# An attention and mixture-of-experts block: another order at the end of the attention, and gathers that read the token list where it lies

## The edit

The last two calls of `step` become a `tail` of their own on each engine, with a for batch 7 and r for batch 6. The denominators of batch 7 are made by token (`den_by_token`, 128 tokens by 16 heads in four tiles), inverted from PSUM, widened by ACT to one number per channel, transposed by PE and copied by ACT to where `normalise` reads; its transfers through HBM go. The projections of batch 7 go into `ring[0]` and no longer into `o_bank`; its numerators wait for `normalise` of the tile before (oT_on), no longer for the residual. Batch 6's routing moves on DVE behind the whole attention of batch 7. Batch 7's LayerNorm, transposes, h2T and logits go by tile, the first three tiles and then the fourth, in banks and buffers that are free by then. On SP the weights of experts 0 and 1 are asked for after the last scores, and the gate part of batch 7's rows is written on its own semaphore. The first four gathers read `tok_i` directly; each gathered tile has its own semaphore, and `turn_rows` transposes tile by tile. In many places a helper `wait` that skips values up to zero becomes a plain `wait_ge` with the same value; those lines are left out here.

```diff
+def is_last(b):
+
+    return bool(b) and isinstance(b.n, int) and b.n == BATCH - 1
...
     step(None, batch(last - 1, 1), batch(last - 1, 0), batch(last - 2, 1))
-    step(None, None, batch(last - 1, 1), batch(last - 1, 0))
-    step(None, None, None, batch(last - 1, 1))
+    tail(batch(last - 1, 1), batch(last - 1, 0))
...
+        rden_tok = sb("rden_tok", [P, TILES, HEADS])
...
+        xhat_end = q_exp[:, :, :].rearrange("p k i -> p (k i)").rearrange("p (t d) -> p t d", d=D)
+        h2T_end = kcum
+        rden_wide = xn
...
+        END_LOGITS = quad[:, 3, 2 * P:2 * P + TILES * EXPERTS]
+
+        def logit_bank(b):
+
+            return END_LOGITS if is_last(b) else ring[1] if in_tail(b) else LOGIT_BANK
+
+        def x1_bank(b):
+
+            return ring[0] if is_last(b) else o_bank
+
+        def in_tail(b):
+
+            return isinstance(b.n, int) and b.n >= BATCH - 2
...
-        gathered = [sem(f"gathered{q}") for q in range(2)]
+        gathered = [[sem(f"gathered{q}_{t}") for t in range(SLOT_TILES)] for q in range(2)]
...
-                if not attend and route:
-
-                    wait(sp, S["sc_on"], TILES * 2 * BATCH)
-                    load_expert(0, 0)
-                    load_expert(1, 1)
-                if front:
+                if front and not is_last(front):
...
+            def tail(a, r):
+                load_mod(a)
+
+                sp.wait_ge(S["x1_on"], TILES * (r.n + 1))
+                sp.dma_start(out_tiles[r.n], x1[r.p][:, :, :]).then_inc(x1_out[r.p], 16)
+
+                wait(sp, S["sc_on"], TILES * 2 * BATCH)
+                load_expert(0, 0)
+                load_expert(1, 1)
+
+                sp.wait_ge(mod_in[a.p], 16 * (a.h + 1))
+                rows_gate_end(a)
+
+                sp.wait_ge(S["row_on"], 2 * (r.n + 1))
+                rows_h(r)
+                rows_gate(r)
+
+                sp.wait_ge(S["x1_on"], TILES * (a.n + 1))
+                sp.dma_start(out_tiles[a.n], x1[a.p][:, :, :]).then_inc(x1_out[a.p], 16)
+
+                sp.wait_ge(S["row_on"], 2 * (a.n + 1))
+                rows_h(a)
...
+            def norm2_tiles(b, at, before):
+
+                hold(gp, S["mean2"], TILES * b.n + at.stop)
...
+            def tail(a, r):
+                x_and_bias(a)
+                norm2(r)
+                gate_weights(a)
+                row_h(r, xhat)
+                norm2_tiles(a, slice(0, TILES - 1), 4 * a.n)
+                norm2_tiles(a, slice(TILES - 1, TILES), 4 * a.n + 4)
+                row_h(a, xhat_end)
...
-                gp.tensor_copy(list_in[q][:, :], tok_i[:, 0, bass.ds(SLOT_TILES * e, SLOT_TILES)])\
-                    .then_inc(S["list_ld"], 1)
-                hold(gp, S["list_ld"], e + 1)
+                if isinstance(e, int):
+                    tokens = tok_i[:, 0, SLOT_TILES * e:SLOT_TILES * (e + 1)]
+                else:
+                    tokens = list_in[q][:, :]
+                    gp.tensor_copy(tokens, tok_i[:, 0, bass.ds(SLOT_TILES * e, SLOT_TILES)])\
+                        .then_inc(S["list_ld"], 1)
...
-                        in_offset=bass.IndirectOffsetOnAxis(ap=list_in[q][:, t:t + 1], axis=0),
-                        bounds_check=TOKENS - 1, oob_is_err=False).then_inc(gathered[q], 16)
...
                     front_kt(front, 0)
-                    front_den(front)
+                    if not is_last(front):
+                        front_den(front)
                     front_kt(front, 1)
+                    if is_last(front):
+                        widen_rden()
                     spread_q(front)
                 if early:
...
+            def widen_rden():
+                wait(act, rden_tok_on, 1)
+                act.activation(rden_wide[:, :, :].rearrange("p t (h d) -> p t h d", d=HD),
+                               rden_tok[:, :, :].unsqueeze(3).to_broadcast([P, TILES, HEADS, HD]), ACT.Copy)                    .then_inc(rden_wide_on, 1)
+
+            def rden_rows_of(b):
+                for k in range(KH):
+                    act.wait_ge(rden_turned, k + 1)
+                    act.activation(rden[b.p][:, k, :], ring[k][:, :], ACT.Copy).then_inc(rden_all, 1)
+
+            def route_h_tile(b, t):
+                act.wait_ge(S["rh_mm"], KH * b.n + t + 1)
+                for k in range(KH):
+                    act.activation(h2T_end[:, k, tok(t)], quad[:, t, tok(k)], ACT.Identity,
+                                   bias=mod_T[:, 2, k, b.n:b.n + 1],
+                                   scale=mod_T[:, 3, k, b.n:b.n + 1]).then_inc(S["h2T_on"], 1)
+
+            def tail(a, r):
+                rden_rows_of(a)
+                normalise_x1(r)
+                route_h(r)
+                route_e(r)
+                act.wait_ge(S["rstd2_on"], 4 * (a.n + 1))
+                x1_tiles(a, xhat_end, range(TILES - 1))
+                for t in range(TILES - 1):
+                    route_h_tile(a, t)
+                act.wait_ge(S["rstd2_on"], 4 * (a.n + 2))
+                x1_tiles(a, xhat_end, range(TILES - 1, TILES))
+                route_h_tile(a, TILES - 1)
+                route_e(a)
...
+                elif is_last(b):
+                    wait(pe, rden_tok_on, 1)
...
+            def den_by_token(b):
...
+                for t in range(TILES):
+                    for k in range(KH):
+                        last = mm(DEN_BANK[:, t * HEADS:(t + 1) * HEADS], qk[:, k, tok(t)], head_sum[:, k, :],
+                                  start=(k == 0), stop=(k == KH - 1))
+                last.then_inc(S["den_mm"], 1)
+
+            def turn_rden(b):
+
+                wait(pe, S["k_tok_on"], 2 * BATCH)
+                wait(pe, S["lists_on"], BATCH - 2)
+                wait(pe, rden_wide_on, 1)
+                for k in range(KH):
+                    for t in range(TILES):
+                        last = nc.tensor.transpose(ring[k][:, tok(t)], rden_wide[:, t, k * P:(k + 1) * P],
+                                                   ident[:, :])
+                    last.then_inc(rden_turned, 1)
...
+                pe.wait_ge(S["masked"], 2 * (TILES * b.n + t + 1))
+                if is_last(b) and t > 0:
+                    wait(pe, S["oT_on"], TILES * b.n + t)
+                else:
+                    wait(pe, S["x1_on"], TILES * b.n + t)
...
             def out_project(b, t):
...
+                pe.wait_ge(S["oT_on"], TILES * b.n + t + 1)
+                pe.wait_ge(S["wog_on"], KH * (b.n + 1))
+                if is_last(b):
+                    wait(pe, S["x1_on"], TILES * b.n + t)
+                    wait(pe, rden_all, KH)
+                for k in range(KH):
+                    last = mm(x1_bank(b)[:, 0:D], oT[t % 2][:, k, :], wog[:, k, :], start=(k == 0),
                               stop=(k == KH - 1))
                 last.then_inc(S["wo_mm"], 1)
...
+            def turn_tile(b, t):
+                if t == 0:
+                    wait(pe, S["masked"], 2 * TILES * BATCH)
+                pe.wait_ge(S["xhat_on"], TILES * b.n + t + 1)
+                for k in range(KH):
+                    last = nc.tensor.transpose(quad[:, t, tok(k)], xhat_end[:, t, k * P:(k + 1) * P], ident[:, :])
+                last.then_inc(S["rh_mm"], 1)
+
+            def logits_tile(b, t):
+                pe.wait_ge(S["h2T_on"], KH * b.n + KH * (t + 1))
+                for k in range(KH):
+                    last = mm(END_LOGITS[:, t * EXPERTS:(t + 1) * EXPERTS], h2T_end[:, k, tok(t)],
+                              emb_sb[:, k, :], start=(k == 0), stop=(k == KH - 1))
+                if t == TILES - 1:
+                    last.then_inc(S["lg_mm"], 1)
...
+                else:
+                    wait(pe, S["lists_on"], b.n)
+                    pe.wait_ge(S["logits_on"], b.n + 1)
...
+            def tail(a, r):
+                scores(a, 0)
+                turn_rden(a)
+                out_project(r, 3)
+                update_state(a, 0)
+                scores(a, 1)
+                update_state(a, 1)
+                numerator(a, 0)
+                scores(a, 2)
+                numerator(a, 1)
+                out_project(a, 0)
+                update_state(a, 2)
+                scores(a, 3)
+                numerator(a, 2)
+                out_project(a, 1)
+                route_h(r, 1, None)
+                numerator(a, 3)
+                route_h(r, 0, None)
+                out_project(a, 2)
+                route_logits(r)
+                out_project(a, 3)
+                route_counts(r, None)
+                for t in range(TILES - 1):
+                    turn_tile(a, t)
+                for t in range(TILES - 1):
+                    logits_tile(a, t)
+                route_lists(r)
+                turn_tile(a, TILES - 1)
+                logits_tile(a, TILES - 1)
+                route_counts(a, None)
+                route_lists(a)
...
-                wait(pe, gathered[q], SLOT_TILES * loads_of(e, q))
-                for k in range(KH):
-
```

(56 more changed lines are left out.)

268 lines of the change are left out of this document (145 added, 123 removed).

## What the kernel has to compute

```
h = layernorm(x) * (1 + ca) + sa
q, k = elu(h Wq + bq) + 1, elu(h Wk + bk) + 1 ;  v = h Wv + bv      # 16 heads of 16
num = causal(q k^T) v + q S          # chunks of 128 tokens, state S summed over the chunks before
den = sum(q * cumsum(k))             # one number per token and head
x = x + ga * ((num / den) Wo + bo)
h = layernorm(x) * (1 + cb) + sb
weights = softmax of the two largest of h . expert_embeddings
each expert keeps its first 512 tokens in order of token number (cumsum over all tokens)
out = relu(h[index] W1) W2 * weight ;  x = x + gb * scatter_add(out, index)
```

## The kernel as it stood

| | us |
|---|---|
| median of three runs (lowest to highest) | 513.25 (510.47 to 516.6) |
| the profiled execution | 512.24 |
| its span, first to last instruction | 510.4 |
| PE busy, share of the span | 405.6, 79% |
| DVE busy | 320.1, 63% |
| POOL busy | 227.0, 44% |
| ACT busy | 190.1, 37% |

### One profiled run, no edit

The page is one execution under the profiler, slowest core; times in us unless marked ns, Lnnn a source line. Parts: engine busy times, 40 slices in busy tenths (PEclk is TensorE's granted clock), DMA queues, the critical chain, the costliest instruction groups (busy, mean ns, idle before and its releaser), DMA issues.

```text
span 510.4 us, 9185 instructions
## 1 busy us (share of the span) xinstructions
PE 405.6 (79%) x3218; PEld 288.4 (57%) x3218; DVE 320.1 (63%) x857; ACT 190.1 (37%) x314; POOL 227.0 (44%) x267
## 2 busy tenths in 40 slices
PE   3776889899899898898898887874129999999750
PEld 0333555655655665665665655654128888888640
DVE  5452855777777777788788779382714666666420
ACT  1445325525525425526526521202114444444100
POOL 3051142172182182181181171505164888888654
PEclk9997999999999999999999999787558999999895
DMA  8103104103403403403403302308265777775443
GB/s 266 37 0 99 35 6 120 49 7 120 135 6 117 136 7 110 142 5 104 146 4 103 110 6 92 110 1 283 90 172 168 192 189 194 164 166 110 48 50 42
DMA packets 41042, 50.30 MB, mean 99 GB/s; under 512 B 6313, under 2 KB 32938, under 8 KB 41010
## 3 DMA queue, kind: packets, MB, share of 16 engines
q1 hardware_dynamic: 33842, 37.17, 23.1%
q0 software_dynamic: 7168, 12.72, 12.8%
HBM read 32.40 MB, written 17.48 MB: 98 GB/s over the span
## 4 chain that ended last, share of the span: by engine, by line
PE 50%; DVE 13%; POOL 10%; issue 10%; ACT 9%; DMA 4%; SPq 1%; POOLq 1%; ACTq 0%; DVEq 0%
PE bank L795 11%; POOL out L559 6%; PE bank L822 6%; PE quad L856 4%; PE bank L906 4%; PE bank L883 4%; PE bank L931 3%; ACT xhat L658 3%; PE bank L842 3%; PE bank L871 2%; DVE in_slot L1340 2%; POOL xg L546 2%; PE bank L789 2%; DMA x_sb<-x 1%; PE quad L1024 1%
## 5 line engine op out<-in xcount | busy, mean ns | idle before, releaser
L1210 DVE TENSOR_TENSOR sT<-quad,causal 128x1024 f32<-128x1024 f32 x64 | 75.2, 1217 | 16.9 <-PE quad L856 16.8
L473 POOL TENSOR_TENSOR kcum<-qT,kcum 128x512 f32<-128x512 f32 x16 | 20.4, 1278 | 107.1 <-DVE kcum L1184 107.1
L559 POOL DMA_INDIRECT out<-x,list_back x32 | 53.0, 1657 | 10.9 <-issue 7.4
L1024 PE MATMUL bank<-w_hi,in_hi 128*128 128x256 f32 x128 | 37.9, 296 | 8.8 <-DVE in_lo L1441 5.7
L883 PE MATMUL bank<-sT,v_pad 128*32 128x128 f32 x1024 | 41.7, 283 | 0.0
L724 ACT ACTIVATE in_hi<-quad 128x512 fp32r<-128x512 f32 x32 | 19.1, 598 | 58.9 <-PE quad L1026 58.1
L546 POOL DMA_INDIRECT xg<-token_rows,list_in x32 | 35.0, 1093 | 13.1 <-issue 9.7
L906 PE MATMUL bank<-wog,oT 128*128 128x256 f32 x128 | 35.0, 397 | 7.2 <-DVE oT L1200 7.2
L856 PE MATMUL quad<-q_bd,kT 32*128 32x256 f32 x512 | 39.6, 416 | 0.4 <-DVE sT L1210 0.4
L1441 DVE SCALAR_TENSOR_TENSOR in_lo<-quad,in_hi 128x512 fp32r<-128x512 f32 x32 | 22.1, 692 | 24.0 <-ACT in_hi L724 22.2
L1026 PE MATMUL bank<-w_lo,in_hi 128*128 128x256 f32 x128 | 36.9, 288 | 0.0
(11 more groups left out here) (176 smaller groups left out, 947.5 us busy)
## 6 DMA issues: line engine op xcount, KB each, us to landing
token_rows<-h SPq DMA_DIRECT2D x8, 528.0 KB, 3.1
x_sb<-x SPq DMA_DIRECT2D x8, 512.0 KB, 4.2
rden<-rden_rows SPq DMA_DIRECT2D x64, 64.0 KB, 2.3
out<-x SPq DMA_DIRECT2D x8, 512.0 KB, 5.0
token_rows<-mod_all SPq DMA_DIRECT2D x8, 512.0 KB, 4.1
w_sb<-w1T SPq DMA_DIRECT2D x8, 512.0 KB
w_sb<-w2T SPq DMA_DIRECT2D x8, 512.0 KB
mod_all<-mod_rows SPq DMA_DIRECT2D x8, 384.0 KB, 5.3
```

The costliest lines, as they stand in the source:

```text
L559: gp.indirect_dma_start(out=out_rows, out_offset=bass.IndirectOffsetOnAxis(ap=list_back[q][:, t:t + 1], axis=0), in_=y_sb[q][:, t, :], in_ ...
L1024: mm(out, a_hi, b_hi, start=first, stop=False)
L1210: v.tensor_tensor(sT[t % 2][:, 8 * a:8 * (a + 1), :].rearrange("p (r s) i -> p r (s i)", s=2), quad[:, 2 * a:2 * a + 2, :].rearrange("p r ...
```

## Expected

The prediction expected PE to bound batch 7's attention once the DMA wait goes, with POOL's full stretch later; 11.4 + 0.5 + 0.5 + 0.8 = 13.2 us off 512.24 gave 499.0 us, bounds 494.1 to 502.3.

## On the chip

Change in run time: -3.1%.

The changed kernel takes 497.95 us (median of four runs, 494.81 to 500.41), the kernel before took 512.99 beside it (four runs, 510.47 to 516.60): a ratio of 0.9687, 95% interval 0.9619 to 0.9755. The forecast was 499.0 us. The profiled execution of the changed kernel is its slowest, 500.41 us with a span of 498.7. The last experiment profiled the same kernel again (span 493.5), and the two profiles side by side tell the change from the scatter.

| stretch | before | changed | changed, again |
|---|---|---|---|
| start to batch 7's first score | 312.57 | 315.87 | 312.72 |
| from there to the end of its last projection | 33.72 | 22.89 | 22.90 |
| to the token list | 21.10 | 20.39 | 20.37 |
| to expert 0's first product | 13.85 | 11.66 | 11.60 |
| its 24 first products | 8.59 | 7.12 | 8.59 |

A forecast was written before the change was run, and what follows sets the result against it.

The forecast's parts named there:

- Denominators by token: In the step before batch 7's attention, the wider reciprocal on DVE costs 0.3 us, bounds 0 and 0.54.
- PE bounds the stretch: From batch 7's first score to its last projection, PE's work at full clock sets the time: 23.5 us.
- What follows: After batch 7's last projection: batch 6's routing 6.9 us, fourth tile 2.4, batch 7's routing 9.2; token list at 356.0 us.
- the second routing: Batch 7's routing on DVE, from the logits' end to the token list, takes 9.2 us as before.
- step 6: On SP, earlier weight loads gain nothing; batch 7's rows land by about 353 us, 2 to 3 us before the list.
- the 11.4 us to the list: The token list of the last routing comes 11.4 us earlier, at 356.0 us instead of 367.39.
- Gather in place: Without list copy and wait, the first gather gains 0.5 us (0.2 to 2.1), expert 3's gather 0.5 (0.2 to 1.0).
- Transposes by tile: At expert 0's start, PE waits less behind the last landed gather: 0.8 us gained, bounds 0.4 to 1.0.
- Sum: Whole kernel: 11.4 + 0.5 + 0.5 + 0.8 = 13.2 us gained, from 512.24 to 499.0 us.
- the clock's fall in the new stretch: Rival: PE's clock falls for ten microseconds in batch 7's attention, doubling some 5 us of work: 504 us; chance 0.10.
- the rows that bind the first gather: Rival: batch 7's rows land after 356 us, so the first gather waits for DMA: 501.5 us; chance 0.03.
- the change that doesn't reach the end: Rival: something else anchors POOL's full stretch, so the earlier list buys only waiting: 509 to 512 us; chance 0.07.

## Review

### Why the prediction was right, point by point

**Denominators by token:** 0.3 us was forecast. From batch 0's first V product (at 30.48 us before, 33.42 and 30.56 after) to batch 7's first score it takes 282.1 us before, and 282.4 and 282.2 after: 0.1 to 0.4 more. That agrees but shows little: with the denominators through HBM again it takes 282.4 too, and four runs whose edits lie behind this stretch have 283.7 to 284.6.

**PE bounds the stretch:** 23.5 us were forecast from rows at full clock, 22.9 measured, with no pause of PE over 0.5 us. This was right, and the two parts were each shown by undoing them.

**What follows:** 19.6 us were forecast from the last projection to the list, 20.4 measured. The first routing took 6.89 us (6.9 forecast), the fourth tile 2.37 behind the list products (2.4). The routing starts 1.35 us after the projection and not 1.1. The step that failed is the second routing, "9.2 us as before": it took 9.78, and 0.65 of that is gap. I had counted POOL's two multiplications only for when the rows land. Before the change they ended 2.8 us ahead of gap:

```profile
354.35 2.34 POOL L518 TENSOR_TENSOR h<-h,mod_all 128x1024 f32<-128x1024 f32 x1
...
359.47 0.15 DVE L1266 TENSOR_TENSOR gap<-top 128x4 f32<-128x4 f32 x1
```

Now they wait for batch 6's rows to land (to 346.62 us, and last for the gate part, mod_all), and the second pass still runs when gap begins. The rows themselves landed about 3 us ahead of the list (issued at 353.10, some 3 us to land), as step 6 said. The stretch before came out 0.6 us shorter than forecast and this one 0.8 longer; that the 11.4 us to the list hold so well is in part luck.

**Gather in place:** the mechanism was wrong for the first gather. I took 0.5 us, since a subtraction would hold it and make it over 2 us long; it went unheld at 1.32, and the held copy's 1.17 us went whole. For expert 3 I took 0.5 as well, and nothing came: in the table above the stretch before that gather is unchanged. The copy cost 0.27 us, and ACT's copy to aside ends 0.27 us later than it did, since both halves of the transposes are now released together; with all four at once that 0.27 is gone again. These are two errors that nearly cancel, 1.0 forecast and 1.17 measured: luck.

**Transposes by tile:** 0.8 us was forecast, 0.7 to 0.9 measured at the first product.

**Sum:** 13.2 us were forecast. The stretches that repeat gave 13.7, less at most 0.4 for the denominators. The difference of the medians, 15.0 us, is the same within their scatter. The bounds of the steps, added up, give gains of about 18.4 and 9.6 us and not 18.1 and 9.9; nothing hangs on that. The rivals each have a row against them: the clock's fall in the new stretch the clock of 1.00, the rows that bind the first gather (released by tok_i, not by a DMA), and the change that doesn't reach the end the last row of the table.

The Trainium skill, page "SBUF — State Buffer", section "Who interferes with whom", states that a DVE instruction with two SBUF inputs contends with a GpSimd instruction that reads SBUF, that one in a two-port mode contends with GpSimd too, and that whoever issues first gets the shared ports for the whole instruction while the other waits. The 0.80 and 1.74 us of gap agree, which has two inputs and ends with POOL's, and so does the held copy, which ends 0.04 us behind the subtraction. The 5.56 us of in_slot agree if it runs in such a mode, which no row here shows. The prediction used the rule in one direction (DVE holds POOL), for a gather that began ahead of the subtraction it was to meet, and left out the other.

### What to carry to other kernels

When work is moved in time on DVE or POOL, list what the *other* of the two runs in the new place, since either can hold the other for a whole instruction. A wait can be a shield: before taking it away, look at what the released work will meet. Where PE is about to do dense work after a wait in pieces, idle products in the pauses can keep its clock: in both runs with them the 24 products took 5.74 us, without them 7.1 to 8.6. Here that gain is too small to be seen in the time.
